# Turned, contiguous copies and diagonal tiles for the matmuls of an axial attention on one core

### Which function is being tuned?

```python
y = ln_c(x)                                     # over the last axis
q, k, v = (einsum('oc,ncij->noij', w, y) for w in (Wq, Wk, Wv))
qk  = einsum('ncij,nchj->nihj', q, k) / d       # "scores"
qrq = einsum('ncij,chi->nihj', q, rq) / d       # "relative scores"
krk = einsum('ncij,chi->nihj', k, rk) / d
weight = softmax(qk + Gq * qrq + Gk * krk, axis=3)
x = x + einsum('nihj,nchj->ncij', weight, Gv1 * v) \
      + einsum('nihj,chi->ncij', weight, Gv2 * rv)   # "weighted sums", "relative values"
t = tokens(x)                                   # (16, 1024, 32)
wx = batch_norm(ln_t(t) @ W.T)
y_t = sigmoid(wx_t + y_(t-1) @ V.T)             # scan over the 1024 tokens
out = t + y
```

### What does the change do?

y, u and the weights lose the runs of four. y is kept row by row; ScalarE (for q 0 to 2) and VectorE (q 3) write a copy with i and j exchanged, and that copy is spread on the zero-padded tiles. The softmax weights are treated alike by four ScalarE copies (`turn_weights`). The moving reads of scores and weighted sums become contiguous, the weight reads of scores and values have a stride of 32 elements. The relative parts no longer use the padded tiles: 16 DMAs make `y_by_q`, in which partition group and image index are exchanged, and each matmul is one 32 x 32 tile on the diagonal. The relative values come out in the exchanged order; VectorE adds them to a second load of x in that order (`relv_out`), 32 DMAs bring the sums back to `x2`, and `residual` waits for these. The order on TensorE, the banks and the place of the value projections change too.

```diff
-        y = y_tile.. "p (q jp i t) -> p q jp i t", t=RUN
-        y_bd = spread4.. "p q g (jp i t) -> p q g jp i t"
+        y = y_tile.. "p (q i j) -> p q i j"
+        y_bd = spread4.. "p q g (j i) -> p q g j i"
...
-        WSUM_BANK = [2, 0]
-        WX_BANK = [4, 5]
+        WSUM_BANK = [0, 4]
+        WX_BANK = [2, 3]
...
# DMA queue of SP
             def spread_y(q):
-                wait_y(sp, q)
+                sp.wait_ge(S["y_turned_act"], q + 1)      # q = 3: y_turned_dve
...
-                    sp.dma_start(spread4[group(g), q, g, :], y_tile[group(g), IMG * q:IMG * (q + 1)]
+                    sp.dma_start(spread4[group(g), q, g, :], turned_y[q][group(g), :]).then_inc(S[f"y_in{q}"], 16)
+            def regroup_y(q):
+                wait_y(sp, q)
+                for g in range(G):
+                    sp.dma_start(v_tile[group(q), IMG * g:IMG * (g + 1)], y_tile[group(g), IMG * q:IMG * (q + 1)]
+                                 ).then_inc(S["y_by_q_in"], 16)
+            def load_x_by_q(q):
+                sp.dma_start(x_by_q[group(q), :, :, :].rearrange("p g i j -> p g (i j)"),
+                             x.rearrange("(q g) c i j -> q c g (i j)", g=G)[q]).then_inc(S["x_by_q_in"], 16)
+            def regroup_part(k):          # k 0 to 3 on ScalarE's queue, 4 to 7 on SP's
+                half, q = k // Q, k % Q
+                rows = slice(HALF * half, HALF * (half + 1))
+                sp.wait_ge(S["relv_ready"], 4 * (half + 1))
+                for g in range(G):
+                    sp.dma_start(x2[group(g), q, rows, :], x_by_q[group(q), g, rows, :]).then_inc(S[f"part_in{k}"], 16)
...
             spread_y(0)
+            regroup_y(0)
             spread_y(1)
+            regroup_y(1)
             ... rv ...
-            spread_y(2)
             spread_y(3)
+            regroup_y(2)
+            regroup_y(3)
+            for q in range(Q):
+                load_x_by_q(q)
...
# GpSimd: the third ln_scale moves here from VectorE; weigh() works in place
-            def add_input(n):
-                pool.wait_ge(S["relv_ready"], n + 1)
-                nc.gpsimd.tensor_tensor(x2[:, :, rows, :], x2[:, :, rows, :], xin[:, :, rows, :], ALU.add
-                                        ).then_inc(S["x2_part"], 1)
-            add_input(0) ... add_input(7)
...
# ScalarE
-            def relv_out(n): ...
+            def turn_y(q):
+                wait_y(act, q)
+                rows, turned = turn_of(q)
+                nc.scalar.copy(turned, rows).then_inc(S["y_turned_act"], 1)
+            def turn_weights(n):
+                act.wait_ge(S["weights"], n + 1)
+                act.wait_ge(S["score_sum"], n + 1)
+                nc.scalar.copy(weights[:, n, :, :], att_m[:, n, :, :].rearrange("p m j -> p j m")).then_inc(S["weights_turned"], 1)
...
+            turn_y(0)
             u_half(0, 0)
             u_half(0, 1)
...
+            turn_y(1)
             act.wait_ge(S["r_product"], 1)
...
+            turn_y(2)
+            for g in range(G):
+                act.dma_start(spread4[group(g), 2, g, :], turned_y[2][group(g), :]).then_inc(S["y_in2"], 16)
+            u_half(2, 0)
...
+            act.wait_ge(S["y_in1"], 16 * G)
+            u_half(3, 0)
...
             score_exp(1)
+            value_out(0), value_out(1), turn_weights(0), value_out(2), value_out(3), turn_weights(1)
+            score_exp(2), value_out(4), value_out(5), score_exp(3), value_out(6), value_out(7)
+            turn_weights(2), turn_weights(3)
...
# VectorE
+            def relv_out(n):
+                rows = slice(ROWS * n, ROWS * (n + 1))
+                dve.wait_ge(S["relv_product"], n + 1)
+                dve.wait_ge(S["x_by_q_in"], 16 * Q)
+                nc.vector.tensor_tensor(x_by_q[:, :, rows, :], side_bank(n).rearrange("p (i g j) -> p g i j", i=ROWS, g=G),
+                                        x_by_q[:, :, rows, :], ALU.add).then_inc(S["relv_ready"], 1)
...
             score_max(3)
+            relv_out(0)
+            relv_out(1)
             weight_sum(2)
+            relv_out(2)
+            relv_out(3)
             weight_sum(3)
+            relv_out(4) ... relv_out(7)
...
             def residual(k):
-                dve.wait_ge(S["x2_part"], 4 * (half + 1))
+                dve.wait_ge(S[f"part_in{k}"], 16 * G)
...
# TensorE
             def score(half, j, q):
-                        u[:, q, j // RUN, :, j % RUN], y_bd[:, q, :, j // RUN, HALF * half:HALF * (half + 1), j % RUN],
+                        u[:, q, :, j], y_bd[:, q, :, j, HALF * half:HALF * (half + 1)],
             def relative_scores(n):
-                               r_fac[:, ROWS * n + k, :], y_bd[:, q, :, :, ROWS * n + k, :], start=True, stop=True)
+                               r_fac[group(q), ROWS * n + k, :], y_by_q[group(q), :, ROWS * n + k, :],
             def project_values(n):
-                               y[:, q, j // RUN, :, j % RUN], w_bd[:, 0, :], start=True, stop=True)
+                               y[:, q, :, j], w_bd[:, 0, :], start=True, stop=True)
             def relative_values(n):
-                               rv_t[:, ROWS * n + k, :], att_bd[:, 2 * half + g // 2, :, :, g % 2, row + k, :],
+                               rv_t[group(q), ROWS * n + k, :], att_rows[group(q), half, :, row + k, :],
             def weighted_sums(half, rows):
-                               v_t[:, j, g, :], att_bd[:, 2 * half + g // 2, :, j // RUN, g % 2, :, j % RUN],
+                               v_t[:, j, g, :], att_bd[:, 2 * half + g // 2, :, j, g % 2, :],
...
             project_u(3)
-            project_values(0)
-            project_values(1)
             scores_a(range(Q)).then_inc(S["score_a"], 1)
             pe.wait_ge(S["r_ready"], 1)
+            pe.wait_ge(S["y_by_q_in"], 16 * Q * G)
             for n in range(4):
                 relative_scores(n)
...
-            values 2 to 7, relative values 0 to 3, weighted sums 0, relative values 4 to 7, weighted sums 1
+            values 0 to 3, relative values 0 to 3, values 4 to 7, weighted sums 0, relative values 4 to 7, weighted sums 1
```

More of the change, by code:

```diff
@@ L20 @@
 CHUNKS = 4
-RUN = 4
 WARM = 10
@@ L61, in metaformer_kernel @@
         att_tile = sb("att_tile", [P, COLS])
-        y = y_tile[:, :].rearrange("p (q jp i t) -> p q jp i t", q=Q, i=C, t=RUN)
-        y_bd = spread4[:, :, :, :].rearrange("p q g (jp i t) -> p q g jp i t", i=C, t=RUN)
-        att_bd = spread4[:, :, :, :].rearrange("p x q (jp g i t) -> p x q jp g i t", g=2, i=HALF, t=RUN)
+        y = y_tile[:, :].rearrange("p (q i j) -> p q i j", q=Q, i=C)
+        y_bd = spread4[:, :, :, :].rearrange("p q g (j i) -> p q g j i", i=C)
+        att_bd = spread4[:, :, :, :].rearrange("p x q (j g i) -> p x q j g i", g=2, i=HALF)
         centred = rel_tile[:, :].rearrange("p (q i j) -> p q i j", q=Q, i=C)
-        u = u_tile[:, :].rearrange("p (q jp h t) -> p q jp h t", q=Q, h=C, t=RUN)
+        u = u_tile[:, :].rearrange("p (q h j) -> p q h j", q=Q, h=C)
+        y_by_q = v_tile[:, :].rearrange("p (g i j) -> p g i j", g=G, i=C)
+        x_by_q = xin[:, :, :, :]
+        turned_y = [att_tile[:, 3 * IMG:4 * IMG], u_tile[:, 3 * IMG:4 * IMG], att_tile[:, 0:IMG], att_tile[:, 3 * IMG:4 * IMG]]
         x2 = u_tile[:, :].rearrange("p (q i j) -> p q i j", q=Q, i=C)
@@ L76, in metaformer_kernel @@
         att = att_tile[:, :].rearrange("p (x g i j) -> p x g i j", x=CHUNKS, g=2, i=HALF)
-        weights = rel_tile[:, :].rearrange("p (x jp m t) -> p x jp m t", x=CHUNKS, m=C, t=RUN)
+        att_rows = att_tile[:, :].rearrange("p (b g i j) -> p b g i j", b=2, g=G, i=HALF)
+        weights = rel_tile[:, :].rearrange("p (x j m) -> p x j m", x=CHUNKS, m=C)
         att_m = att_tile[:, :].rearrange("p (x m j) -> p x m j", x=CHUNKS, j=C)
@@ L117, in metaformer_kernel @@
         ps = ctx.enter_context(nc.psum_tensor("ps", [P, 8, BANK], F32))
-        names = """x_in0 x_in1 x_in2 x_in3 x_in4 wqk_in w_in r_in_s rv_in gates_in gates2_in affine_in zeros average_set x2_part
-        spread_zero0 spread_zero1 spread_zero2 spread_zero3 y_in0 y_in1 y_in2 y_in3 att_in0 att_in1 att_in2 att_in3
+        names = """x_in0 x_in1 x_in2 x_in3 x_in4 x_read x_by_q_in wqk_in w_in r_in_s rv_in gates_in gates2_in affine_in zeros average_set
+        spread_zero0 spread_zero1 spread_zero2 spread_zero3 y_in0 y_in1 y_in2 y_in3 y_by_q_in part_in0 part_in1 part_in2 part_in3 part_in4 part_in5 part_in6 part_in7 att_in0 att_in1 att_in2 att_in3
         nought_set eps1_set eps2_set bn_eps_set ones_set blank_set turned wv_set w_spread
         m_product m_set w_set r_product r_ready rv_scaled rv_set
-        ln_sum ln_mean ln_centred_dve ln_centred ln_squared ln_sum2 ln_std ln_rstd y_ready_dve y_ready_pool
+        ln_sum ln_mean ln_centred_dve ln_centred ln_squared ln_sum2 ln_std ln_rstd y_ready_dve y_ready_pool y_turned_act y_turned_dve
         u_product u_half rel_product rel_ready score_a score_b_low score_b_high score_sum score_max score_shifted
```

(132 more changed lines are left out.)

33 lines of the change are left out of this document (9 added, 24 removed).

### What did one profiled run look like?

One profiled execution on the slowest core, in us unless ns is written; L12 is line 12 of the kernel. 1 busy time (PEld: TensorE's weight loads), 2 busy tenths in 40 slices (PEclk: granted clock), 3 DMA queues, 4 the chain that ended last, 5 costly groups with the idle time before them and its releaser, 6 DMA issues.

```text
span 150.8 us, 4736 instructions
## 1 busy us (share of the span) xinstructions
PE 112.5 (75%) x2064; PEld 80.6 (53%) x2064; DVE 96.1 (64%) x150; ACT 75.5 (50%) x158; POOL 74.7 (50%) x69
## 2 busy tenths in 40 slices
PE   0478995899999999499986992719529978999400
PEld 0213311489989799379965990211112337999300
DVE  5898973300029589570079732179989769888992
ACT  8956678520261946893024233101353359999400
POOL 8987549700005778699817366942522000004940
PEclk9999999999999999999999999555555899999975
DMA  4885297600000007504610000000000000000567
GB/s 143 291 205 103 58 225 179 144 0 4 9 7 0 4 4 168 114 4 109 142 40 7 7 4 0 0 0 0 0 0 0 0 0 0 0 4 0 155 192 211
DMA packets 8288, 9.56 MB, mean 63 GB/s; under 512 B 2316, under 2 KB 6412, under 8 KB 8268
## 3 DMA queue, kind: packets, MB, share of 16 engines
q1 hardware_dynamic: 8268, 9.26, 24.3%
HBM read 2.97 MB, written 2.10 MB: 34 GB/s over the span
## 4 chain that ended last, share of the span: by engine, by line
DVE 30%; PE 21%; ACT 14%; POOL 12%; issue 9%; DMA 6%; SPq 6%; POOLq 0%; DVEq 0%
PE ps L954 5%; PE ps L1011 5%; DMA gates<-in_L_conv_Gk_dram 5%; ACT warm L636 4%; DVE att_tile L720 4%; DVE xin L333 3%; POOL u_tile L417 3%; PE ps L1022 3%; DVE stat L750 3%; DVE u_tile L746 3%; POOL att_tile L383 3%; POOL y_tile L411 3%; DVE y_tile L339 3%; DVE soft L724 2%; PE ps L974 2%
## 5 line engine op out<-in xcount | busy, mean ns | idle before, releaser
L1022 PE MATMUL ps<-rel_tile,w_bd 128*128 128x512 f32 x16 | 14.3, 999 | 10.0 <-DVE rel_tile L780 9.9
L339 POOL TENSOR_TENSOR y_tile<-xin,u_tile 128x256 f32<-128x256 f32 (+1 forms) x7 | 7.1, 1049 | 24.4 <-DVE xin L333 24.4
L383 POOL TENSOR_TENSOR att_tile<-att_tile,soft 128x1024 f32<-128x1024 f32 x4 | 9.6, 2394 | 18.7 <-DVE soft L724 18.7
L954 PE MATMUL ps<-spread,u_tile 128*32 128x64 f32 x512 | 16.7, 302 | 0.3 <-issue 0.3
L720 DVE TENSOR_TENSOR att_tile<-ps,rel_tile 128x1024 f32<-128x1024 f32 x4 | 5.8, 1456 | 16.7 <-ACT rel_tile L489 16.7
L954 PEld LDWEIGHTS ps<-spread,u_tile 128*32 128x32 f32 x512 | 15.9, 139 | 0.6 <-issue 0.6
L1011 PE MATMUL ps<-spread,v_tile 128*32 128x64 f32 x512 | 15.6, 297 | 0.0
L1011 PEld LDWEIGHTS ps<-spread,v_tile 128*32 128x32 f32 x512 | 15.2, 128 | 0.0
L746 DVE TENSOR_TENSOR u_tile<-ps,u_tile 128x512 f32<-128x512 f32 x8 | 6.1, 769 | 13.5 <-PE ps L1011 9.4
L1022 PEld LDWEIGHTS ps<-rel_tile,w_bd 128*128 128x128 f32 x16 | 3.8, 289 | 18.5 <-DVE rel_tile L780 17.9
L489 ACT COPY rel_tile<-ps 128x512 f32<-128x512 f32 x8 | 6.9, 898 | 13.6 <-PE ps L974 13.5
(11 more groups left out here) (100 smaller groups left out, 242.0 us busy)
## 6 DMA issues: line engine op xcount, KB each, us to landing
spread<-y_tile SPq DMA_DIRECT2D x16, 128.0 KB, 2.4
spread<-rel_tile SPq DMA_DIRECT2D x16, 128.0 KB, 2.7
out_dram<-y_tile SPq DMA_DIRECT2D x8, 256.0 KB, 2.3
xin<-in_x_dram SPq DMA_DIRECT2D x3, 512.0 KB, 4.9
xin<-in_x_dram SPq DMA_DIRECT2D x2, 256.0 KB, 2.7
att_tile<-in_L_conv_rv_dram SPq DMA_DIRECT2D x4, 128.0 KB, 2.6
att_tile<-in_L_conv_rq_dram SPq DMA_DIRECT2D x1, 128.0 KB, 6.6
att_tile<-in_L_conv_rk_dram SPq DMA_DIRECT2D x1, 128.0 KB, 7.5
```

What stands on the lines that cost most here:

```text
L339: return eng.tensor_tensor(result[:, :, rows, :], back[:, at:at + P * k].rearrange("p (q i j) -> p q i j", q=Q, i=k), x2[:, :, rows, :], A ...
L383: nc.gpsimd.tensor_tensor(att_m[:, n, :, :], att_m[:, n, :, :], soft[:, 0, n, :].unsqueeze(2).broadcast_to([P, C, C]), ALU.subtract).then_ ...
L954: return nc.tensor.matmul(ps[group(q), first + j // 8, at:at + G * HALF].rearrange("p (g i) -> p g i", g=G), u[:, q, j // RUN, :, j % RUN] ...
L1022: nc.tensor.matmul(bank(WX_BANK[k % 2]), w_bd[:, 1, :], by_row(tokens, k), start=True, stop=True).then_inc(S["wx_product"], 1)
```

### How long did it take before?

| | |
|---|---|
| median of 3 runs | 153.76 us (152.63 to 155.67) |
| profiled execution | 152.63 us, span 150.8 us |
| TensorE matmul / weight load busy | 112.5 us (75%) / 80.6 us (53%) |
| VectorE busy | 96.1 us (64%) |
| ScalarE busy | 75.5 us (50%) |
| GpSimd busy | 74.7 us (50%) |
| chain that ended last | VectorE 30%, TensorE 21%, ScalarE 14%, GpSimd 12%, issue 9%, DMA 6%, DMA queue 6% |

### Faster or slower?

Slower: a run takes 5.4% more time than it did.

The changed kernel took 163.6 us (160.64 to 166.2, 12 runs), the kernel before 155.39 us beside it (152.63 to 158.19, 12 runs): the ratio is 1.0543, 95% interval 1.0466 to 1.062. By these medians that is slower by 8.2 us. Executions of one kernel fall into a faster and a slower state, and the ratios compare the faster ones alone, by whose means the changed kernel took 162.0 us and the kernel before 153.6, a difference of 8.3 us.

The account below looks back on a forecast made before the run. The prediction took TensorE to bound the kernel from 31 to 90 us, then VectorE and GpSimd. Front +1, middle 0 and TensorE's matmuls -4 us sum to -3 us, giving 150.8 us, range 144 to 158.

Parts of the forecast that it names:

- later front: Before the scores: turns and transfer issues on ScalarE start them 3 us later, 2 us of values move behind: +1 us.
- the middle: First residual unit near 85 instead of 76.28 us, four units in about 14 us, second half at 99 us: 0.
- faster matmuls: Scores and first weighted sums on TensorE: contiguous moving reads at 25 ns give back 5.3 us, of which 4 counted.
- the transfers: Added DMA work: 48 small transfers, 0.62 us of queue each; no term for the second load of x.
- The argument against it: On TensorE: values with contiguous moving reads cost the same 32 ns, so 4 of 5.3 us were counted.
- The strongest way to a slower time: Weights read at a 128-byte stride lengthen scores and values by 8 ns each, 6 us, without moving-side gain: about 160 us.

### Why the kernel became slower, and why the prediction was wrong

The prediction was 150.8 us with a range of 144 to 158; 163.6 us were measured, slower where faster was forecast. It had added up +1 us for a later front, 0 for the middle and -4 us for faster matmuls.

*The main cause: the second load of x stopped TensorE.* The change loads x once more, 2 MB in the exchanged order, while the first scores run. With it queued the DMA engines were full until 48 us (a share of 0.94 to 1.06 in each 2 us from 36 us on), and TensorE stood still for 6.01 us before the last of the 256 matmuls of the first scores, then ran the first 128 relative scores in 6.16 us, at a granted clock of 0.50 up to 54 us. Without that load the stop was 0.48 us, the relative scores took 3.73 us, at a granted clock of 1.00, and the kernel took 156.34 us: the ratio to the kernel before fell from 1.0543 to 1.0159, so about 6 of the 8.3 us were this load. Held back by a wait, the load moved the stop (5.62 us at the last scores) and the kernel kept its time, 164.36 us. With the load cut into eight pieces of which one was in flight, the stop was 0.76 us and the kernel took 158.25 us.

What TensorE lacked was its own instructions. The stops come after runs of 126 to 128 matmuls, each with its weight load, which makes 256 instructions; and the page of the profile lists a queue for instructions,

```profile
q8 instruction: 16, 0.26, 0.7%
```

16 packets of 16 KB, which fits the 2064 matmuls and 2064 weight loads of TensorE (4128 / 256 = 16.1). The trace has each packet. The queues' packets from 38.3 to 46.0 us, then from 46.0 to 47.5 us:

```profile
q1 hardware_dynamic: 449, 1.63, 101.9%
```

```profile
q1 hardware_dynamic: 77, 0.31, 103.0%
q8 instruction: 1, 0.02, 5.7%
```

During the stop only data moved until one instruction packet came. It began at 46.07 us and took 1.36 us, and TensorE went on 1.3 us after it had landed. It began 6.30 us after the start of the run of 128 matmuls that stands before the stop; without the load, and with the load in pieces, the packet at this place began 1.13 us after the start of that run. The stops at such boundaries, in all eight traces, end 1.2 to 1.6 us after an instruction packet landed. So, by these times, the packet waited behind the queued data, and TensorE for the packet.

*The failing step: the transfers.* The prediction counted 48 small transfers and their issue time, and gave the second load of x no term at all: it stood at nothing, without a reason, and cost about 6 us. The prediction asked of each transfer only when its data would be needed, and not what would stand behind it in the queue.

*The front.* The prediction put the scores 3 us later, and the front at +1 us, since 2 us of values move behind them. They started at 35.02 instead of 30.57 us, 4.4 us later (5.1 us later in the execution without the load). ScalarE's third turn, its four transfer issues and TensorE's last projection for u follow each other:

```profile
24.36 2.05 ACT L530 COPY att_tile<-y_tile 128x1024 f32<-128x1024 f32 x1 [0.59 <-POOL y_tile L177]
...
26.43 3.36 ACTq L567 DMA_DIRECT2D spread<-att_tile  x4
...
30.57 3.38 PE L1012 MATMUL ps<-y_tile,m_fac 32*32 32x512 f32 x16 [4.27 <-ACT u_tile L508]
```

In the kernel before, the same projection and the first scores:

```profile
26.93 1.92 PE L946 MATMUL ps<-y_tile,m_fac 32*32 32x512 f32 x16 [2.26 <-ACT u_tile L484]
...
30.57 2.12 PE L954 MATMUL ps<-spread,u_tile 128*32 128x64 f32 x62
```

The turn took 2.05 us, as the prediction had read from a strided pass (2.04 us). What it left out is the projection by TensorE at the end, 3.38 us instead of 1.92: after 4.27 us without a matmul the granted clock was 0.54 to 0.61 there.

*The middle.* The prediction put the first unit of the residual at 85 us and the first four units at 14 us, with the second half at 99 us. Measured: 91.21 us, 18.6 us and 109.84 us; with the load alone left out 87.06, 15.2 and 102.25 us. So the mechanism (the unit waits behind VectorE's eight additions, and GpSimd no longer stands between) was right, and most of the error came from the load. The way back of the sums, 32 transfers of which ScalarE issued 16, shows as waits of 1.90 and 1.37 us on VectorE, but with it alone left out the kernel took 162.66 us, a ratio of 1.0545 against 1.0543: it was not what made the kernel slower.

*TensorE's speed.* The prediction reckoned with 25 ns per narrow matmul at best and counted 4 us as won. The 25 ns were the author's assumption, and no run shows them as a bound: in busy time scores came to 12.5 / 512 = 24 ns and weighted sums to 8.7 / 512 = 17 ns. The argument against it, that values with contiguous moving reads cost the same 32 ns, did not carry over: they have 128 moving columns, scores and weighted sums 64. The gain in busy time, 4.2 and 6.9 us, is larger than forecast, but stops took the place of most of it, without the load too. The first weighted sums in the kernel before and in the changed kernel without the load:

```profile
68.44 7.71 PE L1011 MATMUL ps<-spread,v_tile 128*32 128x64 f32 x256
```

```profile
73.53 1.98 PE L1075 MATMUL ps<-spread,v_tile 128*32 128x64 f32 x123 [0.69 <-ACT v_tile L521]
76.32 2.16 PE L1075 MATMUL ps<-spread,v_tile 128*32 128x64 f32 x128 [0.81 <-issue]
80.60 0.31 PE L1075 MATMUL ps<-spread,v_tile 128*32 128x64 f32 x5 [2.12 <-issue]
```

From start to end that is 7.7 and 7.4 us, and for the first scores 8.74 and 8.65 us. In this execution seven stops at the boundaries between instruction packets come to 9.0 us from 35 to 94 us. In none of the eight traces do two such packets begin less than 3.34 us apart; over a longer stretch that makes 26 ns for each of 128 matmuls (an estimate, 3.34 / 128), so that matmuls of 30 to 33 ns fit and matmuls of 17 to 24 ns end in stops. This is the prediction's second wrong term: faster matmuls were counted as time won. With the load and the way back both left out the kernel took 154.87 us, ratio 1.0005. How much of the rest the later front took was not separated by a run.

*The strongest way to a slower time* that the prediction named, weight reads at a stride of 128 bytes that lengthen scores and values by 8 ns each (an assumed figure that no run shows), is visible in the weight loads (138 to 198 ns for the scores, 136 to 162 ns for the values, medians) but not in the sum: the busy time of the scores fell in spite of it, from 16.7 to 12.5 us, and that of the values went from 8.2 to 8.0 us.

### What carries over to other kernels?

A transfer can cost more than the wait for its data: here TensorE, with 2 MB queued, stopped for 6.01 us after a run of 128 matmuls with their weight loads, and its granted clock was 0.50 after that. Load in pieces with few in flight beside dense matmuls (one in flight: a stop of 0.76 us), in a shape that writes all 128 partitions (354 to 371 GB/s here, against 205 to 221 GB/s with 32), and look in the trace for idle time put down to "issue" under a full DMA line. When a change adds transfers, list each one's bytes and window before counting what it saves. And when matmuls get much shorter, compare start and end of their stretch and not the busy time: here the first weighted sums took 7.4 us from start to end without the load, 7.7 us before the change, and the stops ate most of the gain.

### What did the runs show of the hardware that was not expected?

TensorE's instructions came as DMA packets, 16 of 16 KB for 2064 matmuls and 2064 weight loads, which is one for about 128 matmuls with their weight loads. With data queued they were late: from 38.3 to 46.0 us the changed kernel's trace has 449 packets of data and none of instructions. Behind a queue of 2 MB one began 6.30 us after the start of a run of matmuls, where without that queue it began after 1.13 us.

Narrow matmuls were faster after the change of the moving operand's stride: weighted sums with the same contiguous weights went from 15.6 to 8.7 us of busy time when their 64 moving columns changed from elements 16 bytes apart to contiguous runs of 16; that is 30 against 17 ns per matmul. No run changed the stride alone.

With the weights' stride the duration of one weight load changed too (ns, smallest, median, largest). The scores' weights went from 16 to 128 bytes between elements (line 954 before, 1020 after):

```profile
L954 PEld LDWEIGHTS ps<-spread,u_tile x512: 134/138/163, 30.5 to 55.5; 128*32 128x32 f32 x171
```

```profile
L1020 PEld LDWEIGHTS ps<-spread,u_tile x512: 132/198/228, 35.0 to 64.5; 128*32 128x32 f32 x171
...
L1078 PEld LDWEIGHTS ps<-spread,v_tile x512: 106/110/110, 80.1 to 100.3; 128*32 128x32 f32 x171
```

138 became 198 ns, while the contiguous weights of the weighted sums load in 110 ns; scores came to 24 ns per matmul where weighted sums reached 17.

And the same 2 MB of x moved at 354 to 371 GB/s as 128-partition transfers and at 205 to 221 GB/s as 32-partition ones.
